# A mixture of experts with a low-rank layer: z split one step ahead, slots marked by GpSimd, no products of ones at the start

**Profiler page.** One profiled execution on the slowest core, in us unless ns is written; L12 is line 12 of the kernel. 1 busy time (PEld: TensorE's weight loads), 2 busy tenths in 40 slices (PEclk: granted clock), 3 DMA queues, 4 the chain that ended last, 5 costly groups with the idle time before them and its releaser, 6 DMA issues.

```text
span 279.5 us, 5205 instructions
## 1 busy us (share of the span) xinstructions
PE 259.4 (93%) x1217; PEld 213.3 (76%) x1217; DVE 231.9 (83%) x397; ACT 181.4 (65%) x331; POOL 147.2 (53%) x465
## 2 busy tenths in 40 slices
PE   7898999999999999999999999999997788767985
PEld 7667888988888888988888888888885566555862
DVE  4996879999999989899999999998786675576682
ACT  5953868777777777877767777775643452535542
POOL 0592762849495866707664444660079972660000
PEclk9997999999999999999999999999998997999999
DMA  6752033333323433332333312300000101100012
GB/s 201 272 174 90 4 114 113 115 113 114 113 113 128 143 143 141 122 117 113 114 113 113 106 34 85 113 1 0 2 1 0 39 0 40 39 38 38 0 40 75
DMA packets 7042, 23.96 MB, mean 86 GB/s; under 512 B 1136, under 2 KB 1648, under 8 KB 7024
## 3 DMA queue, kind: packets, MB, share of 16 engines
q1 hardware_dynamic: 6880, 23.50, 23.9%
q10 hardware_dynamic: 144, 0.26, 0.3%
HBM read 21.66 MB, written 2.10 MB: 85 GB/s over the span
## 4 chain that ended last, share of the span: by engine, by line
PE 84%; DVE 10%; ACT 3%; issue 2%; DVEq 0%; ACTq 0%
PE G L332 8%; PE G L333 8%; PE D L332 8%; PE G L334 8%; PE U L332 8%; PE U L333 8%; PE U L334 8%; PE D L333 8%; PE D L334 8%; DVE a_lo L791 2%; PE OB L442 2%; DVE g L803 2%; DVE z_lo L839 2%; PE OB L334 1%; PE HB L332 1%
## 5 line engine op out<-in xcount | busy, mean ns | idle before, releaser
L556 ACT ACTIVATE g<-G 128x512 f32<-128x512 f32 x110 | 65.9, 599 | 60.6 <-PE G L334 44.3
L978 POOL CAST xg<-x_hl 128x64 fp32r x256 | 70.7, 329 | 32.8 <-issue 32.8
L803 DVE TENSOR_TENSOR g<-g,U 128x512 f32<-128x512 f32 x98 | 67.2, 685 | 21.5 <-PE U L334 16.7
L791 DVE TENSOR_TENSOR a_lo<-g,a_hi 128x512 fp32r<-128x512 f32 x98 | 69.7, 712 | 0.1
L543 ACT ACTIVATE a_hi<-g 128x512 fp32r<-128x512 f32 x98 | 61.1, 623 | 0.7 <-DVE g L803 0.7
L1028 POOL TENSOR_TENSOR w_raw<-y 128x32 f32 x128 | 34.6, 309 | 28.8 <-DVE y L817 17.0
L785 DVE TENSOR_TENSOR w_lo<-w_raw,w_hi 128x512 fp32r<-128x512 f32 x62 | 43.9, 708 | 0.0
L537 ACT ACTIVATE w_hi<-w_raw 128x512 fp32r<-128x512 f32 x69 | 43.0, 623 | 0.0
L332 PE MATMUL D<-a_hi,w_hi 128*128 128x512 f32 (+1 forms) x92 | 33.4, 363 | 0.0
L333 PE MATMUL D<-a_lo,w_hi 128*128 128x512 f32 (+1 forms) x92 | 32.9, 358 | 0.0
L334 PE MATMUL D<-a_hi,w_lo 128*128 128x512 f32 (+1 forms) x92 | 32.8, 357 | 0.0
(11 more groups left out here) (169 smaller groups left out, 502.6 us busy)
## 6 DMA issues: line engine op xcount, KB each, us to landing
w_raw<-skill_w SPq DMA_DIRECT2D x23, 768.0 KB, 4.2
acc<-xT SPq DMA_DIRECT2D x8, 256.0 KB, 5.7
out_dram<-w_raw SPq DMA_DIRECT2D x8, 256.0 KB, 2.0
w_raw<-shared_w SPq DMA_DIRECT2D x2, 256.0 KB, 4.9
w_raw<-shared_w ACTq DMA_DIRECT2D x1, 256.0 KB, 2.9
cond_er<-condT SPq DMA_DIRECT2D x16, 4.0 KB
const_sb<-const SPq DMA_DIRECT2D x1, 216.0 KB, 5.9
const_sb<-const SPq DMA_DIRECT2D x1, 195.5 KB, 4.6
```

Of the source, the lines that this page charges most:

```text
L556: act.activation(g[(ring + j) % NB][:], G[j % 2][:], ACT.Gelu_apprx_tanh).then_inc(gelu_done, 1)
L791: dve.tensor_tensor(a_lo[a][:], U[q % 2][:] if early else g[a][:], a_hi[a][:].bitcast(f32), ALU.subtract).then_inc(alo_done, 1)
L803: dve.tensor_tensor(U[j % 2][:] if early else g[a][:], g[a][:], U[j % 2][:], ALU.mult).then_inc(mul_done, 1)
L978: last = pool.tensor_copy(x[:, :, i * S:(i + 1) * S], x_hl[:, :, ds(row[i], S)])
```

**Starting point.**

| what | value |
|---|---|
| median of three runs | 280.23 us |
| the profiled execution | 281.28 us, span 279.5 us |
| busy over the span | TensorE 93%, VectorE 83%, ScalarE 65%, GpSimd 53% |
| 18 to 24 us | TensorE products busy 4.13 of 6 us, VectorE 5.33, granted clock 0.95 |
| 24 to 30 us | TensorE 6.00 of 6 us, granted clock 0.77 |
| 30 to 210 us | TensorE 180.00 of 180 us, granted clock 1.00 |
| 210 to 222 us | TensorE 9.15 of 12 us, granted clock 0.86 |
| 222 to 236 us | TensorE 10.90 of 14 us, VectorE 8.15, ScalarE 5.08, granted clock 0.88 |
| 236 to 250 us | TensorE 10.18 of 14 us, VectorE 9.92, ScalarE 6.80, granted clock 1.00 |
| start to start of 512-column products in one run | 0.23 us at the full clock, 0.43 us at the lower one (from 232.21 to 234.34 us) |
| one row addition of a pair by GpSimd, 16 to a tile | 4.30 us a tile |
| starts of the z products of tiles 0 to 5 | 213.16, 222.97, 231.61, 241.37, 250.01, 258.17 us |

**Computes.**

```python
def _gemma_mlp(x, gate_w, up_w, down_w):
    g = jnp.einsum('bsh,hi->bsi', x, gate_w)
    u = jnp.einsum('bsh,hi->bsi', x, up_w)
    return jnp.einsum('bsi,ih->bsh', jax.nn.gelu(g, approximate=True) * u, down_w)

# _L0_cond_ref: dense_w holds the two normalised softmax weights of each row
out = sum over e of dense_w[:, e] * _gemma_mlp(x, skill_gate[e], skill_up[e], skill_down[e])
out = out + _gemma_mlp(x, shared_gate, shared_up, shared_down)

# _L1_cond_ref
out = jnp.einsum('btc,oc->bto', x, W_base) + b_base
h = jnp.einsum('btc,erc->bter', x, As)
lora = jnp.einsum('bter,eor,be->bto', h, Bs, w)
return out + lora * SCALING

# reference
x = x + _L0_cond_ref(x, cond_8, ...)
x = x + _L1_cond_ref(x, cond_8, ...)
```

**Change tried.** In units 27 to 29 the splitting of z for tile t + 1 is placed a step or more ahead of the products that read it; the h products come first and the wait for the output bank stands between them and the OB products; the low-rank products move from steps 1 to 3 and 0 of the next unit to steps 0 to 3. `mark_slots` moves from VectorE to GpSimd, after its low parts of x tiles 1 to 4, with a semaphore `pos_ready`; the copy of `ident` moves into it. The ten products of ones and the memset that feeds them are gone.

```diff
--- before.py
+++ after.py
@@ -56,7 +56,7 @@
 GU = 2 * I
 WC = GU + NB * H
 NC = 3
-WARM = 10
+MARK = 5
 CH = WC // NC
 
 
@@ -214,7 +214,7 @@
         o_done, out_ready = sem("o_done"), sem("out_ready")
         stored = [sem(f"stored{i}") for i in range(OUTS)]
         dve_step = sem("dve_step")
-        warm_ready = sem("warm_ready")
+        pos_ready = sem("pos_ready")
 
         block = ctx.enter_context(nc.Block())
 
@@ -427,19 +427,16 @@
                 pe.wait_ge(zlo_done, t + 1)
                 if t > 0:
                     pe.wait_ge(hlo_done, t)
-                    pe.wait_ge(out_ready, t)
                 z = (z_hi[t % 2][:], z_lo[t % 2][:])
                 product(HB[:], lora[0], z, True, True).then_inc(h_done, 1)
+                if t > 0:
+                    pe.wait_ge(out_ready, t)
                 product(OB[:], lora[1], z, True, False)
 
             def lora_out_product(t):
 
                 pe.wait_ge(hlo_done, t + 1)
                 product(OB[:], lora[2], (h_hi[:], h_lo[:]), False, True).then_inc(o_done, 1)
-
-            pe.wait_ge(warm_ready, 1)
-            for _ in range(WARM):
-                pe.matmul(OB[:, 0:P], g[3][:, 0:P], g[3][:, 0:P], start=True, stop=True)
 
             def count_products():
 
@@ -485,11 +482,13 @@
 
             unit(26, 1, "s", "f", 2, t=3)
             pe.wait_ge(lora_split, 1)
-            for v, t in ((27, 0), (28, 2), (29, 4)):
-                steps = [(0, lora_out_product, (t - 1,))] if t > 0 else []
-                unit(v, (v + 1) % 2, "s", "s", 2, t=v - 23, after_step=steps + [
-                    (1, lora_in_products, (t,)), (2, lora_out_product, (t,)), (3, lora_in_products, (t + 1,))])
-            unit(30, 1, "s", "s", 2, t=7, after_step=[(0, lora_out_product, (5,))])
+            unit(27, 0, "s", "s", 2, t=4, after_step=[(2, lora_in_products, (0,)), (3, lora_out_product, (0,))])
+            for v in (28, 29):
+                t = 2 * (v - 28) + 1
+                unit(v, (v + 1) % 2, "s", "s", 2, t=v - 23, after_step=[
+                    (0, lora_in_products, (t,)), (1, lora_out_product, (t,)),
+                    (2, lora_in_products, (t + 1,)), (3, lora_out_product, (t + 1,))])
+            unit(30, 1, "s", "s", 2, t=7, after_step=[(0, lora_in_products, (5,)), (1, lora_out_product, (5,))])
             down(30, 1, "s", 2, 2, (sh_hi, sh_lo))
             down(30, 1, "s", 2, 3, (sh_hi, sh_lo))
 
@@ -619,12 +618,12 @@
 
             unit(26, 1, between=[(0, split_lora, ())])
             act.wait_ge(bias_in, 16)
-            for v, t in ((27, 0), (28, 2), (29, 4)):
-                steps = [(1, output, (t - 1, OB))] if t > 0 else []
-                unit(v, (v + 1) % 2, between=steps + [
-                    (1, split_z, (t,)), (1, split_h, (t,)), (3, output, (t, OB)),
-                    (3, split_z, (t + 1,)), (3, split_h, (t + 1,))])
-            unit(30, 1, between=[(1, output, (5, OB)), (2, split_z, (6,))])
+            unit(27, 0, between=[(1, split_z, (0,)), (2, split_h, (0,)), (3, split_z, (1,)), (3, output, (0, OB))])
+            for v in (28, 29):
+                t = 2 * (v - 28) + 1
+                unit(v, (v + 1) % 2, between=[(0, split_h, (t,)), (1, split_z, (t + 1,)), (1, output, (t, OB)),
+                                              (2, split_h, (t + 1,)), (3, split_z, (t + 2,)), (3, output, (t + 1, OB))])
+            unit(30, 1, between=[(0, split_h, (5,)), (1, output, (5, OB)), (2, split_z, (6,))])
             high_part(first_step(30, "s") + NB - 1, 1)
             split_h(6)
             output(6, OB)
@@ -645,7 +644,6 @@
                 dve.wait_ge(dve_step, n)
 
 
-            dve.memset(g[3][:], 1.0).then_inc(warm_ready, 1)
             dve.wait_ge(cond_in, 16)
             seen(step(dve.reduce_max(negmax[:, 0:1], logits[:], AX.X)))
             dve.tensor_scalar(negmax[:, 1:2], negmax[:, 0:1], -1.0, None, ALU.mult).then_inc(negmax_ready, 1)
@@ -761,15 +759,7 @@
                 seen(step(dve.tensor_tensor(place, at_full, moved[:], ALU.add)))
                 seen(step(dve.tensor_tensor(
                     place_k[:], hot[:], place.unsqueeze(1).to_broadcast([P, K, E]), ALU.mult)))
-                step(dve.reduce_sum(pos[:], place_k[:], AX.X))
-
-            def mark_slots():
-
-                dve.wait_ge(const_rest_in, 16)
-                seen(count[0])
-                for k in range(K):
-                    dve.tensor_scalar(at_slot[:, k, :], const_sb[:, C_IOTA:C_ID], pos[:, k:k + 1], None, ALU.is_equal)
-                dve.tensor_copy(pos_rep[:], pos[:].unsqueeze(2).to_broadcast([P, K, P])).then_inc(slots_ready, 1)
+                dve.reduce_sum(pos[:], place_k[:], AX.X).then_inc(pos_ready, 1)
 
             count_units()
 
@@ -868,7 +858,7 @@
 
             unit(0, 1, ring=0, between=[(0, keep_halves, ()), (0, number_fulls, ()), (1, compare_units, ()),
                                          (2, name_experts, ()), (3, place_rows, ())])
-            unit(1, 0, ring=0, between=[(0, mark_slots, ()), (2, finish_shared, (0, 1, 0))])
+            unit(1, 0, ring=0, between=[(2, finish_shared, (0, 1, 0))])
             weighed = [0]
 
             def slot_weights_copied():
@@ -912,18 +902,18 @@
             unit(26, 1, between=[(1, finish_routed, (25, 0, "f")), (2, split_lora, ())])
             seen(scaled)
 
-            def lora_steps(j, t):
-
-                return [(j, split_z, (t,)), (j, weigh_h, (t, HB, HB[:])), (j, split_h, (t,))]
-
-            unit(27, 0, between=[(0, add_pairs, (0,)), (1, finish_shared, (26, 1, 3))] + lora_steps(1, 0)
-                 + [(2, add_pairs, (1,))] + lora_steps(3, 1))
-            unit(28, 1, between=[(0, add_pairs, (2,)), (1, finish_shared, (27, 0, 4))] + lora_steps(1, 2)
-                 + [(2, add_pairs, (3, 27))] + lora_steps(3, 3))
-            unit(29, 0, between=[(0, add_pairs, (4, 28)), (1, finish_shared, (28, 1, 5))] + lora_steps(1, 4)
-                 + [(2, add_pairs, (5, 29))] + lora_steps(3, 5))
-            unit(30, 1, between=[(0, add_pairs, (6,)), (1, finish_shared, (29, 0, 6, 7)), (2, add_pairs, (7,)),
-                                 (2, split_z, (6,))])
+            def scaled_h(j, t, finished=0):
+
+                return [(j, weigh_h, (t, HB, HB[:])), (j, add_pairs, (t + 1, finished)), (j, split_h, (t,))]
+
+            unit(27, 0, between=[(0, add_pairs, (0,)), (1, finish_shared, (26, 1, 3)), (1, split_z, (0,))]
+                 + scaled_h(2, 0) + [(3, split_z, (1,))])
+            unit(28, 1, between=scaled_h(0, 1) + [(1, finish_shared, (27, 0, 4)), (1, split_z, (2,))]
+                 + scaled_h(2, 2, 27) + [(3, split_z, (3,))])
+            unit(29, 0, between=scaled_h(0, 3, 28) + [(1, finish_shared, (28, 1, 5)), (1, split_z, (4,))]
+                 + scaled_h(2, 4, 29) + [(3, split_z, (5,))])
+            unit(30, 1, between=scaled_h(0, 5) + [(1, finish_shared, (29, 0, 6, 7)), (2, split_z, (6,)),
+                                                   (2, add_pairs, (7,))])
             low_part(first_step(30, "s") + NB - 1, 1)
             finish_shared(30, 1, 7, 8)
             weigh_h(6, HB, HB[:])
@@ -948,16 +938,30 @@
             pool.wait_ge(weights_ready, 1)
             w_all = wn[:, 2, :].unsqueeze(2).to_broadcast([P, K, P])
             pool.tensor_copy(w_rep[:, 0], w_all).then_inc(w_rep_done, 1)
-            pool.wait_ge(const_rest_in, 16)
-            pool.tensor_copy(ident[:], const_sb[:, C_ID:C_END])
             pool.wait_ge(w_rep_done, 1)
             pool.tensor_tensor(w_rep[:, 1], w_all, w_rep[:, 0].bitcast(f32), ALU.subtract).then_inc(rep_ready, 1)
 
-            for t in range(1, TILES):
+            def split_x(t):
+
                 pool.wait_ge(x_hi_done, t + 1)
                 c = slice(t * N, (t + 1) * N)
                 pool.tensor_tensor(x_hl[:, 1, c], acc[:, c], x_hl[:, 0, c].bitcast(f32), ALU.subtract
                                    ).then_inc(x_lo_done, 1)
+
+            def mark_slots():
+
+                pool.wait_ge(const_rest_in, 16)
+                pool.tensor_copy(ident[:], const_sb[:, C_ID:C_END])
+                pool.wait_ge(pos_ready, 1)
+                for k in range(K):
+                    pool.tensor_scalar(at_slot[:, k, :], const_sb[:, C_IOTA:C_ID], pos[:, k:k + 1], None, ALU.is_equal)
+                pool.tensor_copy(pos_rep[:], pos[:].unsqueeze(2).to_broadcast([P, K, P])).then_inc(slots_ready, 1)
+
+            for t in range(1, MARK):
+                split_x(t)
+            mark_slots()
+            for t in range(MARK, TILES):
+                split_x(t)
 
             pool.wait_ge(tables_ready, 1)
             pool.wait_ge(x0_lo_done, 1)
```

**Predicted.** The prediction took TensorE as the limit, with VectorE close. From 280.2 us it took 13.1 us for the late stage and 2.5 us for the start, giving 264.6 us, range 261.5 to 269.5 us (8 times in 10).

**Effect.** Faster: a run takes 6.1% less time than it did.

The kernel after takes 263.07 us, median of four runs (262.85 to 263.81), beside 280.06 us for the kernel before (279.8 to 281.33): a ratio of 0.939, 95% interval 0.936 to 0.942, or 17.0 us less. The forecast was 264.6 us with a range of 261.5 to 269.5.

What follows compares the result with a forecast made beforehand.

Steps and rivals of the forecast that it cites:

- this cause: Units 27 to 29: z split a step ahead removes TensorE's six waits for its low part, 11.4 us in all.
- The second price of a wait: Late stage: after two of the six waits the clock falls, 1.6 us each time, 3.2 us together.
- The allowance for new waits: Late stage: VectorE, with about 5.4 us of work per 6.3 us tile, is close to the limit; 1.5 us allowed.
- The h chain: Late stage: weigh, high part, low part run behind twelve products, 2.8 us, and need about 2.1 us.
- The idle time of the page: Units 27 to 29: TensorE's six waits for the low part of z taken as 11.4 us, the longest 2.1 us.
- The start: Start of the kernel: marking moved to GpSimd and products of ones removed together give 2.5 us.
- Taking the marking of the slots off VectorE: Start: removes TensorE's 1.87 us idle behind the marking and about 1.4 us of low clock; gives 3.2 us.
- Taking the ones away: Start: first shared products run at the low clock, much hidden behind VectorE's routing operations; costs 0.7 us.
- late term: Late stage, units 27 to 29: 11.4 us of waits plus 3.2 of clock less 1.5 of new waits, 13.1 us.

**Why the forecast held, and which terms were off.**

**The main cause is that z is split a step before TensorE reads it.** In units 27 to 29 of the kernel before, TensorE reached the products of z while VectorE was still at the shared unit's product and low part, with the low part of z behind them; six times it stood idle, 11.4 us by the profile. With the late part of the change alone (z split a step ahead, the low-rank products in their new steps, the later wait for the output bank) the kernel took 264.77 us beside 279.85 us: 15.1 us less, of the 17.0 us of the whole change. With the whole change but z split in the step that reads it, it took 273.21 us, 10.1 us more than the 263.07 us of the changed kernel, and six waits, 8.5 us in all, were back. The forecast named this cause, and it is shown. The new steps of the products have a share that the forecast did not name: with them alone the six waits are 8.5 for 11.4 us; at three of them VectorE's addition to `acc` no longer stands before the low part of z, which is most of it.

**The second price of a wait is the clock.** In the profiled run of the kernel before, the clock fell to its lower level, 1.2 GHz, after two of the six waits, with products 0.43 us apart for 0.23, as the forecast counted: 3.2 us. With seven unread products put into each wait, and z no earlier, the clock stayed at its full level, 2.4 GHz, and the stage of units 27 to 30 took 57.9 for 61.0 us; the kernel took 276.93 us for 279.85. The 24 later runs of the kernel before give the price a second time, by their mean granted clock: 281.15 to 281.25 us at 0.981 and 0.982 of full (3 runs; the profiled one has 0.981), 279.51 to 280.30 at 0.987 and 0.988 (10), 277.83 to 278.84 at 0.994 (10), and 276.03 at 1.000 (1). So about 3 to 4 us of its median are low clock, and against that one run at full clock the change is worth 13.0 us. When the clock falls is not settled: it fell after waits of 2.07 and 2.13 us and not after a third of 2.13 us in the same execution, and waits of 1.85 to 1.88 us behind the marking were followed by a granted clock of 0.77 or 0.78 between 24 and 30 us in two kernels and of 1.00 in two others. The Trainium skill, "TensorE: Matmul & The Clock Gate", Part 1, says that the gate goes by how busy the array was and that its switch shifts between runs of one kernel; the spread of 3.4 us before, and of 1.1 us with the waits filled, agrees.

**The allowance for new waits was not needed.** The forecast took 1.5 us off for waits that would replace the old ones, as VectorE was counted close to the limit. There were none: TensorE was busy 14.00 of 14 us with VectorE at 12.5 of 14. The h chain of about 2.1 us (h is weighed, then its high and its low part are made), behind twelve products (2.8 us), ended 0.5 us early, as counted.

**The idle time of the page was too small a term.** A product is recorded 0.39 us long but the next may start 0.23 us behind it, so idle time counted from a recorded end misses 0.16 us at each wait. From the start of the last down product to that of the z product the six waits are 2.47, 2.13, 2.52, 2.09, 2.52 and 2.05 us; less 0.23 us each that is 12.4 us, not 11.4. With 3.2 us of low clock, and about 0.1 us at each restart (the second product stands 0.34 us behind the first), it makes some 16 us. The stage, from the gate product of unit 27, step 1, to the down product behind the last wait of unit 30, measured 61.0 us before and 45.1 us after, 15.9 us less, with 190 products in either. The forecast had 13.1: it was low by the 1.5 us of allowance and by 1.3 us here.

**The start came out at its forecast of 2.5 us, by two errors that cancel, which is luck.** Taking the marking of the slots off VectorE was put at 3.2 us, 1.87 us of idle time and 1.4 us of low clock. With the ten products of ones put back into the changed kernel, so that its start differs from before in the marking alone, the up product behind the marking starts at 20.26 us for 22.26 before, and GpSimd's first gather 5.56 us behind it (25.82 us) for 7.24 us (29.50): 2.0 us for the wait and 1.7 us for the clock, 3.7 us together. Taking the ones away was put at 0.7 us, the slow products that follow, and cost 1.2 us. The slow products had made VectorE's next work 0.3 us late by the time it came to a cast of 23 numbers; the forecast missed what followed, that the cast, begun early in an instruction of GpSimd and no longer near its end, took 1.12 us for 0.22, and the product behind it was 1.15 us late. By the two traces the changed kernel would be better with the ones kept; the times overlap (261.76 to 262.90 us with them, 262.85 to 263.81 without).

**The sum.** 15.9 us late and 2.5 us at the start are the 18.3 us between the spans of the two profiles; the medians differ by 17.0 us, because the profiled run of the kernel before was one of its slower ones (281.28 us for a median of 280.06), with its clock low in three stretches. The forecast took terms read in that run off the median of the others. That too is luck: a forecast that was short by 2.8 us in its late term was off by only 1.5 us in the time.

**What to carry to other kernels.**

When engines work in program order, put the preparation of an operand (here the high and low part of z) a whole step before the step that reads it; with only the products moved, 8.5 of the 11.4 us of waits stayed. Count such a wait by the starts of the products on both sides, and add what the clock loses after it. Before taking out filler products as dead work, look at what the clock does in the stretch behind them.

**What the runs showed of the hardware that was not expected.**

- A cast of 23 numbers by VectorE took between 0.22 us and 1.12 us, by where it fell in GpSimd's work. The timeline of GpSimd in the kernel after, at the cast that began at 15.24 us and ended at 16.36 us:

```profile
15.03 1.29 POOL L948 TENSOR_TENSOR x_hl<-acc,x_hl 128x512 fp32r<-128x512 f32 x1
16.27 0.29 POOL L954 CAST ident<-const_sb 128x128 fp32r<-128x128 f32 x1
```

  The cast ends 0.04 us behind the instruction of GpSimd (15.03 + 1.29 = 16.32 us) that was running when it began. It does so in all seven kernels: with lengths of 0.22, 0.30, 0.37, 0.44, 0.92, 0.96 and 1.12 us it ends 0.02 to 0.04 us behind the instruction of GpSimd that ran when it began. The shortest and the start of that instruction, in the changed kernel with the ten products of ones put back at its start:

```profile
13.83 1.28 POOL L955 TENSOR_TENSOR x_hl<-acc,x_hl 128x512 fp32r<-128x512 f32 x1
14.93 0.22 DVE L758 CAST expert_i<-expert_f 1x23 int32<-1x23 f32 x1
```

  The Trainium skill, "SBUF — State Buffer", section "SBUF: two separate sides", says that VectorE, for some kinds of its instructions, and GpSimd share one pair of ports as an exclusive lock, held for a whole instruction by the one that starts first; the ends of the cast agree. The copy `pos_rep` took 1.34 us on VectorE, amid such instructions of GpSimd, and 0.40 us on GpSimd; whether it waited for GpSimd too was not tested.
- The granted clock of the profile doesn't show the slow start: the kernel after has 1.00 for the stretch from 5 to 12 us, though its products there stand 0.43 us apart until 10.99 us, as they do where 0.88 is shown. The spacing of the products is the surer sign.
- The clock fell after idle times of about 1.9 to 2.1 us in some executions and not in others, and each stretch of low clock cost about 1.6 us; the runs of one kernel sort by their mean granted clock (281.2, 279.9, 278.3 and 276.0 us in the middle at 0.981, 0.988, 0.994 and 1.000).
